# Summing the scan's weighted states by token, with accumulating fp32 transposes

**Profiler page.** One profiled execution on the slowest core, in us unless ns is written; L12 is line 12 of the kernel. 1 busy time (PEld: TensorE's weight loads), 2 busy tenths in 40 slices (PEclk: granted clock), 3 DMA queues, 4 the chain that ended last, 5 costly groups with the idle time before them and its releaser, 6 DMA issues.

```text
span 190.9 us, 2709 instructions
## 1 busy us (share of the span) xinstructions
PE 183.7 (96%) x763; PEld 86.0 (45%) x763; DVE 150.4 (79%) x251; ACT 132.1 (69%) x300; POOL 97.4 (51%) x100
## 2 busy tenths in 40 slices
PE   7799999999999998999999999989999999999993
PEld 2244535465546543555445357655333333343332
DVE  6386999999999999999999865846777706888503
ACT  2539999999999999999999015556736606666200
POOL 6336299999999989999999700000000314000000
PEclk9999999999999999999999999999999999999998
DMA  4793397768768996899877899000000442000000
GB/s 133 167 224 69 100 302 245 246 238 273 257 216 276 273 285 226 270 287 286 262 258 240 207 199 165 9 0 0 2 3 3 132 128 49 22 0 3 0 0 27
DMA packets 24028, 29.04 MB, mean 152 GB/s; under 512 B 8217, under 2 KB 12798, under 8 KB 24014
## 3 DMA queue, kind: packets, MB, share of 16 engines
q1 hardware_dynamic: 23694, 28.72, 51.7%
q10 hardware_dynamic: 320, 0.16, 0.3%
HBM read 28.43 MB, written 0.44 MB: 151 GB/s over the span
## 4 chain that ended last, share of the span: by engine, by line
PE 51%; POOL 4%; DVE 4%; issue 2%; ACT 0%; POOLq 0%; DVEq 0%
PE ps L1243 20%; PE ps L1263 10%; PE ps L1029 10%; POOL rings L472 4%; PE ps L1036 3%; PE ps L953 1%; DVE rings L763 1%; PE ps L1299 1%; PE ps L1212 1%; PE ps L1160 1%; PE ps L1189 1%; PE ps L1181 1%; DVE t L860 1%; PE ps L1164 0%; PE ps L1201 0%
## 5 line engine op out<-in xcount | busy, mean ns | idle before, releaser
L472 POOL TENSOR_TENSOR rings<-rings,cr 128x512 f32<-128x512 f32 x63 | 78.0, 1283 | 6.9 <-DVE rings L763 6.4
L763 DVE TENSOR_TENSOR_SCAN rings<-rings,ps 128x512 f32<-128x512 f32 x64 | 73.6, 1201 | 0.6
L569 ACT ACTIVATE rings<-delta,a_neg 128x510 f32<-128x510 f32 x64 | 49.9, 872 | 0.0
L647 ACT ACTIVATE si<-ps 128x512 f32<-128x512 f32 (+1 forms) x44 | 26.3, 597 | 23.0 <-PE ps L1243 23.0
L1243 PE MATMUL ps<-fd,wup 64*128 64x512 f32 (+1 forms) x136 | 40.3, 600 | 0.7 <-DVE fd L868 0.5
L550 ACT ACTIVATE scaled<-ps,b_tok 128x128 f32<-128x128 f32 x124 | 40.9, 560 | 0.0
L1029 PE MATMUL ps<-rings,ident 128*128 128x512 f32 x64 | 32.6, 601 | 0.9 <-POOL rings L472 0.7
L1029 PE MATMUL ps<-rings,flip 128*128 128x512 f32 x64 | 32.3, 603 | 0.3
L926 DVE TENSOR_TENSOR rings<-ps,si 128x512 f32<-128x512 f32 (+1 forms) x31 | 21.2, 689 | 13.5 <-ACT si L647 13.2
L494 POOL TENSOR_TENSOR fdg<-fd,gb 64x512 f32<-64x512 f32 x4 | 5.0, 1276 | 48.9 <-DMA gb<-g_rows 48.9
L1243 PEld LDWEIGHTS ps<-fd,wup 64*128 64x128 f32 (+1 forms) x136 | 15.7, 182 | 22.9 <-DVE rings L926 12.2
(11 more groups left out here) (219 smaller groups left out, 180.0 us busy)
## 6 DMA issues: line engine op xcount, KB each, us to landing
cr<-bc_rows SPq DMA_DIRECT2D x48, 256.0 KB, 4.1
br<-bc_rows SPq DMA_DIRECT2D x17, 256.0 KB, 4.8
cr<-c_rows SPq DMA_DIRECT2D x16, 256.0 KB, 4.1
wup<-w_up_dram SPq DMA_DIRECT2D x8, 341.0 KB, 5.1
wdn<-w_down_dram SPq DMA_DIRECT2D x4, 160.0 KB
wdn<-w_down_dram SPq DMA_DIRECT2D x4, 128.0 KB
gb<-g_rows SPq DMA_DIRECT2D x4, 128.0 KB, 4.8
delta<-g_rows SPq DMA_DIRECT2D x4, 128.0 KB, 4.0
```

The lines of the kernel that those rows point to most:

```text
L472: nc.gpsimd.tensor_tensor(hc[:, q], hs[:, q], cr[:, row_slot(n)], ALU.mult).then_inc(weighted, 1)
L569: nc.scalar.activation(da[:, n % AHEAD, :, 1:L], delta[:, k, :].rearrange("p (b l) -> p b l", b=B)[:, :, 1:L], ACT.Exp, scale=a_neg[:, k * ...
L647: nc.scalar.activation(si[0:rows, S % 2, :], ps[0:rows, BANK_H + 2 * (S % 3), :], ACT.Silu).then_inc(silu_ready, 1)
L763: nc.vector.tensor_tensor_scan(hs[:, q, :], da[:, n % AHEAD].rearrange("p b l -> p (b l)"), driven(q), 0.0, ALU.mult, ALU.add).then_inc(sc ...
```

**Starting point.**

| what | value |
|---|---|
| time, median of 3 runs | 192.48 us (192.37 to 193.36) |
| span of the profiled execution | 190.9 us |
| TensorE matmul busy | 183.7 us (96%) |
| VectorE busy | 150.4 us (79%) |
| ScalarE busy | 132.1 us (69%) |
| GpSimd busy | 97.4 us (51%) |
| sum of states (L1029), 128 matmul records | 64.9 us busy (32.6 with `ident`, 32.3 with `flip`) |
| recurrence (L763), 64 instructions | 73.6 us busy |
| weighting on GpSimd (L472), 63 instructions | 78.0 us busy |

**Computes.**

```python
def step(h, inp):
    dt, bt, ct, ut = inp
    h = jnp.exp(dt[..., None] * A) * h + (dt * ut)[..., None] * bt[:, None, :]
    return (h, jnp.einsum('bdn,bn->bd', h, ct))
...
ys = jax.vmap(_selective_scan)(xs, delta, A, Bst, Cst, Ds)
y = ys.sum(0)
...
y = y * jax.nn.silu(z)
return y @ out_proj_w
```

**Modification.** The sum is kept transposed: `BANK_Y` holds [128 tokens, 4 blocks of 128 channels]. Each weighted state is added by four 128x128 transposes that accumulate (`is_transpose=True, start=False`); where `flip` was used, the output's free axis is written in reverse. The skip term is added by four matmuls that have `u` as the stationary operand. At the gate, VectorE first copies the sum to SBUF (`y_tok`, which takes the memory of `du[:, 0]`) in two halves, TensorE turns each half back with two transposes, and VectorE's gate multiply reads those banks.

```diff
+        y_tok = du[:, 0]
...
             dve.wait_ge(y_ready, 1)
+            for b in range(B):
+                one = slice(b * L, (b + 1) * L)
+                nc.vector.tensor_copy(y_tok[:, one], ps[:, BANK_Y, one]).then_inc(ytok_kept, 1)
             dve.wait_ge(z_done, 1)
             for b in range(B):
                 one = slice(b * L, (b + 1) * L)
-                nc.vector.tensor_tensor(yg[:, one], ps[:, BANK_Y, one], zs[:, one], ALU.mult).then_inc(yg_ready, 1)
+                dve.wait_ge(yT_ready, b + 1)
+                nc.vector.tensor_tensor(yg[:, one], ps[:, BANKS_YT[b], 0:L], zs[:, one], ALU.mult).then_inc(yg_ready, 1)
...
-                nc.tensor.matmul(ps[:, BANK_Y, :], d_cross[:, half, :], u[:, half, :], start=(half == 0), stop=False)
+                for t in range(NT):
+                    nc.tensor.matmul(ps[:, BANK_Y, t * P:(t + 1) * P], u[:, half, t * P:(t + 1) * P], d_cross[:, half, :],
+                                     start=half == 0 and t == 0, stop=False, skip_group_check=True)
...
-                nc.tensor.matmul(ps[:, BANK_Y, :], (flip if n // N % 2 else ident)[:], hc[:, q % BODY, :], start=False,
-                                 stop=last_state).then_inc(y_ready if last_state else summed, 1)
+                for t in range(NT):
+                    by_token = ps[:, BANK_Y, t * P:(t + 1) * P]
+                    last = nc.tensor.matmul(by_token[:, ::-1] if n // N % 2 else by_token, hc[:, q % BODY, t * P:(t + 1) * P],
+                                            ident[:], start=False, stop=last_state, is_transpose=True, skip_group_check=True)
+                last.then_inc(y_ready if last_state else summed, 1)
...
             keep_warm(3, BANK_FILL)
+            for b in range(B):
+                pe.wait_ge(ytok_kept, b + 1)
+                for t in (2 * b, 2 * b + 1):
+                    last = nc.tensor.transpose(ps[:, BANKS_YT[b], (t % 2) * P:(t % 2 + 1) * P], y_tok[:, t * P:(t + 1) * P], ident[:])
+                last.then_inc(yT_ready, 1)
```

More of the change, by code:

```diff
@@ L226, in hybrid_kernel @@
         du_spread = sem("du_spread")
-        y_ready, yg_ready, op_ready = (sem(n) for n in ("y_ready", "yg_ready", "op_ready"))
+        y_ready, ytok_kept, yT_ready, yg_ready, op_ready = (
+            sem(n) for n in ("y_ready", "ytok_kept", "yT_ready", "yg_ready", "op_ready"))
         var_ready, sdt_ready, tn_ready, tnT_ready, tnT_kept = (
@@ L314, in hybrid_kernel @@
         PRM_IN = 16 * 4
+        BANKS_YT = (3, 7)
         BANK_H, BANK_O = 0, 6
```

**After the run.** Slower: a run takes 0.53% more time than it did.

The changed kernel takes 194.11 us (median of 22 launches) against 193.61 us (22 launches) for the kernel before on the same chips. The ratio of the two kernels is 1.0053, 95% interval 1.0031 to 1.0074, so about 1.0 us slower. Measured once more, 12 launches against 24, the ratio was 1.0065 (1.0031 to 1.0100).

A forecast was written before the change was run, and what follows sets the result against it. VectorE was taken to set the pace in the scan, with the tail on the path. From 192.48 us, minus 0.2 us gained in the scan, plus 0.3 us for the later gate, came about 192.6 us, between 191.8 and 194.0.

The forecast's parts named there:

- the starting value: Whole kernel: the sum started from 192.48 us for the kernel before.
- A loss of over 0.5%: Whole kernel: slower by over 0.5%, chance 0.18.
- VectorE sets the pace: Scan, 20 to 109 us: VectorE busy 88.33 of 89.00 us, so a faster TensorE returns 0.7 us at most.
- A saving of 0.2 us: Scan: gain counted from VectorE's idle remainder, 0.2 us of at most 0.7 us.
- some 27 us that TensorE was to save in summing: Scan sums: 64 sums save 64 x 0.42 = 27 us of TensorE, nearly all off the path.
- accumulating transposes with a reversed output run like plain ones: Scan sums: assumed four transposes take 0.44 us against 0.86 by matmul; slower ones matter only if over twice as slow.
- Last weighting to first copy: Tail: first copy starts 0.8 us after the last weighting, 0.7 earlier than the gate did.
- First copy to gate multiply: Tail: the copy takes 0.42 us, then transposing back and the handoff 0.57 us.
- The gate was to come 0.3 us later than before: Tail: gate multiply starts 0.3 us later than before, its second half likewise.
- the last four transposes to start at once behind the last weighting: End of scan: the last four transposes start at once, where the last sum had stood behind the one before.
- the fall of the clock for want of work: Scan and drain: granted clock falls from 2.4 to 1.2 GHz, stretching the attention that follows, to about 195 us.
- the 0.7 us by which the earlier copy was to pay for the turn back: Tail: first copy starts 0.7 us earlier than the gate did, 0.8 us after the last weighting.

**Why the prediction was wrong.**

The forecast was 192.6 us, 0.1 us above the kernel before, between 191.8 and 194.0 us. Measured were 194.11 us. The sum started from 192.48 us, the median of three launches of the kernel before; over 22 launches beside those of the changed kernel that median was 193.61. So 1.1 of the 1.5 us between forecast and result are the starting value, and without it the time would have lain in the range. The change itself was to cost 0.1 us and cost about 1.0 (ratio 1.0053, 1.0031 to 1.0074), and that the runs explain. A loss of over 0.5%, which came, had been given a chance of 0.18.

**The main cause.** The turning back of the sum adds 1.03 us between the last weighting and the gate (measured with the sum left as it was and the tail alone added: 1.52 became 2.55 us, the kernel 0.75% slower). It was meant to be paid for by a shorter drain (the end of the scan, where TensorE adds the last states), since the last sum takes half as long. That payment is 0.77 us when TensorE runs at 2.4 GHz (last weighting to the sum being ready: 0.75 us instead of 1.52), and nothing when it runs at 1.2 GHz (1.52 us again, as in the changed kernel's first trace, where the clock was 0.50 of 2.4 GHz from 107 to 110 us). With TensorE kept busy by twelve extra matmuls between the last sums the clock stayed up, the wait was 0.75 us and the kernel as fast as before (ratio 0.9988, 0.9960 to 1.0016). A second trace of the changed kernel, with the clock at 1.00, shows the same 0.75 us.

**What bounds the scan.** That VectorE sets the pace and a faster TensorE gives back little was right. A saving of 0.2 us was forecast, 0.30 was measured (89.25 to 88.95 us from first recurrence to last weighting), and the four other traces with halved summing work, with transposes or with plain matmuls over half the columns, show 88.94 or 88.95 as well. Of some 27 us that TensorE was to save in summing, 0.3 us reached the path, at a single wait of VectorE near 38.7 us.

**What the transposes cost.** That accumulating transposes with a reversed output run like plain ones was right: four take 0.66 us with latency, as four plain ones do, with either order of the output.

**The tail at the full clock.** Last weighting to first copy: 0.8 us forecast, 0.75 measured. First copy to gate multiply: 1.0 us forecast, 1.02 to 1.03 measured. The gate was to come 0.3 us later than before; in the two traces of the new tail where the sums were transposes and the clock held (the changed kernel again, and with TensorE kept busy) it came 0.26 and 0.25 us later. With the scan's gain of 0.30 us, such a launch is within 0.05 us of the kernel before.

**The step that failed.** The sum took TensorE to be at 2.4 GHz when it adds the last states, and the last four transposes to start at once behind the last weighting. In the changed kernel's first trace the clock was 0.50, the last eight transposes took 1.97 us (108.16 to 110.13) instead of 1.20, and the last four still stood behind the four of the state before when the weighting ended at 108.65. The prediction did name the fall of the clock for want of work, in the scan and in its drain, as the strongest way to a slower kernel, but priced it in the wrong place: it would stretch the attention behind, to about 195 us. The attention was not touched (gate to end 77.84 against 77.83 us; the clock was back at 1.00 from 111 us on). What was hit was the drain itself, where TensorE was the last link: the wait for the sum was 1.52 us and not 0.75, and copy to gate 1.17 and not 1.03 us, with the keep-busy matmuls ahead of the turning back started later and at the low clock. Last weighting to gate took 2.69 us where it takes 1.78 at the full clock, together about 0.9 us. So the 0.7 us by which the earlier copy was to pay for the turn back was counted as certain, when it depended on the clock.

**Transposes or idleness?** The Trainium skill, in "TensorE: Matmul & The Clock Gate", section "Part 4: PE-mode transpose", says that work in transpose mode does not count as TensorE being busy in the same way and that the full clock does not engage for it; its measurement is of bf16. The traces here do not bear that out for fp32: from 60 to 98 us of the changed kernel nearly all of TensorE's work is transposes (L1040 and L1048 here), and the clock is 1.00 throughout. The largest groups of that stretch (busy us and mean ns, then idle before) and its window:

```profile
L1040 PE MATMUL ps<-ident,rings 128*128 128x128 f32 x113 | 17.8, 279 | 6.7 <-POOL rings L475 3.9 <-DVE rings L766 2.5
L1048 PE MATMUL ps<-ident,scaled 128*128 128x128 f32 x72 | 11.5, 282 | 3.1 <-DVE rings L766 2.9
L1066 PE MATMUL ps<-du,ident 128*128 128x512 f32 x4 | 2.0, 594 | 0.0
```

```profile
60.00:98.00 38.00, 28.32 (x197) 1.00 0.86 274
```

And the kernel with each sum halved, by plain matmuls, had a fall too, at 54 to 60 us, behind a stretch busy 0.82 of 2 us. The Trainium skill, in "TensorE: Matmul & The Clock Gate", section "A second HAM failure mode: psum-queue depth-cycling", says of a bf16 kernel that frequent short idle times between groups of matmuls let the clock swing between its two levels. The drain of the changed kernel agrees with that in one trace, where TensorE sat idle for 0.57 and 0.87 us between sums just before the clock fell; in its other trace the idle times were 0.57 and 0.88 us and the clock stayed at 1.00.

**What stays open.** Why the fall comes in one launch and not in the next: of two traces of the changed kernel one had it in the drain and one had none, although TensorE's busy share was as low in both (0.95 and 0.78 of 2 us). How often it lands in the drain is not known launch by launch. The times argue that nearly all launches have it: with the clock up the traces allow a loss of -0.30 + 0.26 = -0.04 us, with it down +0.88, and the two timed comparisons show about 1.0 and 1.25 us. Also, half of the launches of the kernel before (41 of 81) and of the kernel with TensorE kept busy (6 of 12) took less than 193 us, but only 2 of 34 of the changed kernel. The remaining 0.1 to 0.4 us is within the intervals. With the turn back left out the trace gained 1.08 us and the timed launches 0.3 to 0.4 us on average; what takes the rest there is open.

**What to carry to other kernels.**

Work taken off an engine that does not set the pace returns only what another engine visibly waited for; here 0.2 us of recorded waiting gave 0.3 us, while TensorE's sums took 24 us less (64.9 to 41.2). A change of layout is paid for at its end, on the path, by a copy, transposes and two handoffs (1.03 us here), so weigh it against the last step that it shortens and not against the sum of all steps. And a stage in which TensorE was kept at its full clock by the very work that is removed needs other work in its place, if the next thing on the path is TensorE's.

**What the runs showed of the hardware.**

- The clock's fall is not a fixed property of a program: the same instructions, with stretches as sparse, ran with a clock of 0.50 at 108 to 110 us in one launch and 1.00 throughout the scan and the drain in another. The three falls in the scans and drains of these traces came behind windows in which TensorE was busy for 0.95, 0.96 and 0.82 of 2 us, and other windows with 0.70, 0.78 and 0.85 of 2 us passed without one.
- Half the clock cost nothing where another engine set the pace: with a fall at 52 to 56 us in one kernel and at 54 to 60 us in another, the scan took 88.95 us as without.
- fp32 transposes accumulate in PSUM, over 64 states and with the output's free axis reversed for half of them, at the rate of plain ones (median 273 ns for one record, as for the plain transposes of the kernel before).
